# A limit of two tiles on GpSimd's row transfers, and sixteen semaphores for the sent rows

## What was changed

Ahead of each tile (two transfers), GpSimd waits until the tile two turns earlier in its order, sent or fetched, has landed. For that each sent tile signals on one of 2 x 8 semaphores instead of one of four per image; SyncE and VectorE wait on eight where they waited on one.

```diff
+MOVING = 2
-        s_sent = [sem(f"rows_sent{i}") for i in range(4)]
+        s_sent = [sem(f"rows_sent{i}") for i in range(2 * TILES)]
...
# SyncE, load_block; VectorE waits in the same form before it writes xf_tok
-                        sp.wait_ge(s_sent[n % 4], 256 * (n // 4 + 1))
+                        for t in range(TILES):
+                            sp.wait_ge(s_sent[n % 2 * TILES + t], 32 * (n // 2 + 1))
...
# GpSimd, send
-                    in_=xf_tok[:, n % XF_RING, t, :], in_offset=None).then_inc(s_sent[n % 4], 16)
+                    in_=xf_tok[:, n % XF_RING, t, :], in_offset=None).then_inc(s_sent[n % 2 * TILES + t], 16)
...
+            def room(turn):
+                if turn < MOVING:
+                    return
+                _, n, t, back = moves[turn - MOVING]
+                if back:
+                    k = n * TILES + t
+                    pool.wait_ge(s_fetched[k % YG_RING], 32 * (k // YG_RING + 1))
+                else:
+                    pool.wait_ge(s_sent[n % 2 * TILES + t], 32 * (n // 2 + 1))
+            moves = sorted([(at(n, POOL_SLOT["send"]) + SEND_STEP * (2 * t + 1), n, t, False)
+                            for n in range(BATCH) for t in range(TILES)] +
+                           [(FETCH_SLOT[n][2 * t + 1], n, t, True) for n in range(BATCH) for t in range(TILES)])
+            turn_of = {(n, t, back): k for k, (_, n, t, back) in enumerate(moves)}
...
                         if g == at(n, POOL_SLOT["send"]) + SEND_STEP * i:
+                            if i % 2 == 0:
+                                room(turn_of[n, i // 2, False])
                             send(n, i)
                         if g == FETCH_SLOT[n][i]:
+                            if i % 2 == 0:
+                                room(turn_of[n, i // 2, True])
                             fetch(n, i)
```

More of the change, by code:

```diff
@@ L791, in attention @@
                         if n >= XF_RING:
-                            dve.wait_ge(s_sent[(n - XF_RING) % 4], 256 * ((n - XF_RING) // 4 + 1))
+                            for t in range(TILES):
+                                dve.wait_ge(s_sent[(n - XF_RING) % 2 * TILES + t], 32 * ((n - XF_RING) // 2 + 1))
                     for t in range(h * HT, (h + 1) * HT):
```

## The program it belongs to

```python
x = x + conv_attention(ln_c(x))            # 4 heads of 32, linear attention, rmsnorm
t = to_tokens(x)                           # (16, 1024, 128)
xf = ln_t(t)
probs = softmax(xf @ gate_w + gate_b)
top2_vals, top2_idx = top_k(probs, 2)      # cw: the two weights per token
for w1, bb1, w2, bb2, we in experts:       # 128 -> 256 -> 128
    acc += we[:, None] * (gelu(xf @ w1 + bb1) @ w2 + bb2)
x = from_tokens(t + acc)
```

## Where the time went without the edit

| what | value |
|---|---|
| median of 3 executions | 935.64 us (935.25 to 936.39) |
| the profiled execution | 934.55 us, span 932.8 us |
| busy PE, POOL, DVE, ACT | 673.8, 601.6, 535.9, 519.6 us |
| sends L484 on POOL, 256 | 263.6 us |
| fetches L498 on POOL, 256 | 248.6 us |
| share of the chain that ended last: POOL, PE, DVE | 30%, 19%, 15% |

### Profiler output for the unedited kernel

How to read it: one execution, slowest core, us unless ns; L and a number is a source line. 1 busy time by engine, 2 the same in 40 slices (tenths; PEclk the granted TensorE clock), 3 DMA queues, 4 the chain that set the end, 5 groups by cost and what they waited for, 6 DMA issues and landing times.

```text
span 932.8 us, 15264 instructions
## 1 busy us (share of the span) xinstructions
PE 673.8 (72%) x3979; PEld 567.3 (61%) x3979; DVE 535.9 (57%) x1839; ACT 519.6 (56%) x1382; POOL 601.6 (64%) x602
## 2 busy tenths in 40 slices
PE   5564528788968797878887796869788867778600
PEld 3442417677757685768675775758576756667500
DVE  3586964757567575766675756857486545122211
ACT  1333326746656574848575674758474836356532
POOL 1107677161676787687877787677767777777274
PEclk9767769989989999889989797989998998899955
DMA  7300227567657668576767675757856686889522
GB/s 171 109 23 28 76 91 215 168 209 207 202 180 200 211 205 264 167 213 206 222 204 233 186 230 179 224 175 221 254 173 188 203 261 211 247 243 316 178 76 67
DMA packets 120862, 173.44 MB, mean 186 GB/s; under 512 B 20792, under 2 KB 82888, under 8 KB 120776
## 3 DMA queue, kind: packets, MB, share of 16 engines
q1 hardware_dynamic: 103352, 138.65, 48.4%
q0 software_dynamic: 16384, 33.59, 12.3%
q10 hardware_dynamic: 1040, 0.21, 0.2%
HBM read 112.86 MB, written 62.14 MB: 188 GB/s over the span
## 4 chain that ended last, share of the span: by engine, by line
POOL 30%; PE 19%; DVE 15%; issue 13%; DMA 9%; ACT 9%; SPq 2%; POOLq 0%; DVEq 0%; ACTq 0%
POOL rows_in L484 16%; POOL y_rows L498 7%; DMA y_rows<-rows_out,row_back 5%; PE ab L993 5%; PE y_ps L1058 4%; PE h_ps L1048 4%; POOL r_rms L469 3%; POOL r L473 2%; DMA rows_out<-yb 2%; PE ab L981 2%; PE ab L968 2%; POOL r L463 2%; DVE bn L687 2%; DMA xb<-rows_in 2%; ACT L544 2%
## 5 line engine op out<-in xcount | busy, mean ns | idle before, releaser
L484 POOL DMA_INDIRECT rows_in<-xf_tok,row_of x256 | 263.6, 1030 | 145.2 <-issue 74.0
L498 POOL DMA_INDIRECT y_rows<-rows_out,row_back x256 | 248.6, 971 | 94.7 <-issue 77.4
L1058 PE MATMUL y_ps<-wb,hid 128*128 128x128 f32 x1472 | 213.4, 292 | 84.8 <-DVE yb L932 65.3
L1058 PEld LDWEIGHTS y_ps<-wb,hid 128*128 128x128 f32 x1472 | 201.0, 205 | 111.0 <-issue 53.3
L1048 PE MATMUL h_ps<-xt,wb 128*128 128x256 f32 x736 | 206.6, 407 | 0.0
L594 ACT ACTIVATE hid<-h_ps,wb 128x256 f32<-128x256 f32 x368 | 159.4, 481 | 56.7 <-PE h_ps L1048 56.5
L932 DVE TENSOR_TENSOR yb<-y_ps,wb 128x256 f32<-128x256 f32 x184 | 77.2, 419 | 145.6 <-PE y_ps L1058 143.6
L1048 PEld LDWEIGHTS h_ps<-xt,wb 128*128 128x128 f32 x736 | 139.7, 208 | 20.7
L588 ACT ACTIVATE xt<-t_ps 128x256 f32<-128x256 f32 x184 | 71.8, 390 | 121.5 <-PE t_ps L1039 121.1
L581 ACT ACTIVATE y_rows<-y_rows,share 128x128 f32<-128x128 f32 x256 | 89.6, 410 | 65.1 <-DMA y_rows<-rows_out,row_back 65.0
L539 ACT ACTIVATE qkv<-ab,r 128x392 f32<-128x392 f32 x128 | 74.7, 589 | 84.0 <-PE ab L981 62.5
(11 more groups left out here) (165 smaller groups left out, 929.1 us busy)
## 6 DMA issues: line engine op xcount, KB each, us to landing
wb<-experts SPq DMA_DIRECT2D x184, 321.0 KB, 4.2
xb<-rows_in SPq DMA_DIRECT2D x184, 128.0 KB
rows_out<-yb SPq DMA_DIRECT2D x184, 128.0 KB
rows_in<-zeros SPq DMA_DIRECT2D x78, 128.0 KB, 2.3
x_sb<-in_x_dram SPq DMA_DIRECT2D x16, 512.0 KB, 3.9
out_dram<-out_sb SPq DMA_DIRECT2D x32, 256.0 KB, 2.5
rows_in<-xf_tok,row_of POOLq DMA_INDIRECT x256
y_rows<-rows_out,row_back POOLq DMA_INDIRECT x256, 3.9
```

The costliest lines, as they stand in the source:

```text
L484: pool.indirect_dma_start(out=rows_in[group_of(n) % 2], out_offset=bass.IndirectOffsetOnAxis(ap=row_of[:, n % X1_RING, k, t:t + 1], axis=0 ...
L498: pool.indirect_dma_start(out=y_rows[:, r, k, :], out_offset=None, in_=rows_out[p % OUT_BUFS][0:BLOCKS[p] * ROWS, :], in_offset=bass.Indir ...
L1058: last = pe.matmul(y_ps[:, i * P:(i + 1) * P], hid[:, q % 2, k, i * P:(i + 1) * P], wb[:, r, HIDDEN + k * CH:HIDDEN + (k + 1) * CH], start ...
```

## A guess before measuring

The prediction took GpSimd, issuing all row transfers, as close to the bound from first fetch to last send. Of 46 us lost with nothing absorbed, about half remains: 22 us more, 957.6 us, range 933 to 990.

## Timing with the edit

The edit cost 4.1% of the run time.

With the change the kernel takes 974.29 us (median of 10, 968.62 to 979.86) against 936.49 us before (median of 10 on the same chips): a ratio of 1.0412, interval 1.038 to 1.0444, or 38 us more. The profiled execution took 978.29 us, 43.7 us more than the profiled one of the kernel before; its span is 976.5 us. In this kernel the send is L486, the fetch L500, the first power L465 and the third L475.

The account below looks back on a forecast made before the run.

Parts of the forecast that it names:

- GpSimd close to being the bound between the first fetch and the last send: From about 267 us to 804 us GpSimd, issuing every row transfer in program order, nearly sets the time.
- 0.55 us lost per two tiles, 46 us in all with nothing absorbed: In GpSimd's transfer loop, median tile frees its place at 5.55 us against 5.0 us; 4.4 us per image, 10.5 images.
- About half would be absorbed, above all by 4.8 us left over per image: GpSimd's spare time per image, and small operations between transfers, take up about half the loss, leaving 22 us.
- Sixteen semaphores cost almost nothing: On SyncE and VectorE, splitting the semaphores adds a few met waits and should cost almost nothing.
- Little loss in the tail: In the tail, landings near the fast end (3.85 us with the second transfer's start) hide under 5.0 us of issuing.
- The strongest way to no loss: Sends land near 2.6 us, fewer transfers shorten other landings, GpSimd's waits fall into idle time: about 934 us.

## Review

### Why the prediction was right in direction and short in size

The prediction forecast 22 us more, 957.6 us; the kernel took 974.29 us, 38 us more. The main cause is shown: GpSimd, whose one program issues all row transfers, stands still until the tile two turns back has landed, 48.0 us beyond its usual gaps between the first fetch and the last send (in profiled executions that differ by 43.7 us). With the limit lifted and the sixteen semaphores kept the kernel took 938.33 us, not told from the 935.15 us of the kernel before on the same chip (ratio 1.0014, interval 0.9982 to 1.0046). With the limit at three tiles, so that nearly all of the same waits are met when they are reached, it took 938.32 us. With the waits for sent tiles alone it took 966.21 us (2.97%, 28 us, by the ratio), with those for fetched tiles alone 946.68 us (1.08%, 10 us).

- **GpSimd close to being the bound between the first fetch and the last send: right.** The last send moved from 804.1 to 846.0 us, and the rest of the program, from there to the end, took 130.5 us against 128.7 us.
- **0.55 us lost per two tiles, 46 us in all with nothing absorbed: the sum came near, its make-up was not right.** The prediction let a tile's place come free 5.55 us after the tile began (1.25 us to its second transfer, 4.3 us of landing), against 5.0 us that issuing two tiles takes anyway. The trace has 48.0 us of new idle time on 360 transfers (90 pairs of tiles) in the stretch, 0.53 us per pair. But that is what remained after the small operations between transfers had given the landings part of their time; how much they gave no view shows. The 4.3 us came from a view in which 24 of 128 landings are known. Sends landed in 3.5 us at the median; fetches in 4.1 us where 35 of 179 are known, and in 3.5 us in the kernel with waits for fetched tiles alone, where 110 of 178 are. The forecast also left out the 0.27 us from a landing to the next issue. By a median of 3.5 us a pair of tiles would lose next to nothing: 1.25 + 3.5 + 0.27 = 5.02 us, against 5.0 us. Yet waits for sends were 31.7 of the 48.0 us. They come from the slow landings, up to 6.1 us; a quick landing, down to 2.2 us, gives nothing back, since GpSimd can't issue sooner than it does. That the sum came out near 46 us was in part luck: an overcharge for the typical transfer stood against the slow ones that a median does not show.
- **About half would be absorbed, above all by 4.8 us left over per image: wrong, and this is the step that failed.** The 4.8 us were the 51.0 us of an image less one stretch of 46.1 us without a pause. That stretch, 499.80 to 545.94 us, holds only 14 of an image's 16 sends. From one image's first power to the next, with all 16 sends and 16 fetches between them, GpSimd worked 48.8 us without a pause in the kernel before:

```profile
492.99 1.68 POOL r L463
...
541.80 1.68 POOL r L463
```

So 2.2 us were left, and not 4.8. The waits of GpSimd before the change agree: 23.8 us in seven waits for VectorE's statistics of the next image, 2.3 us per image over 10.5 images, and 4.8 us in four other gaps in the whole stretch. And little of it was given back: with the change the wait for the statistics shrank by only 5.4 us, to 18.4 us. A likely reason is that the statistics belong to an image whose own work hangs on the same loop, and so come later when GpSimd is late; that is argued from the order of the chain, not isolated by a run. The 48.0 us of new waits lengthened the stretch from the first fetch to the last send by 40.1 us: about a sixth was absorbed, where half was forecast. With the measured 5.4 us taken off in place of half, the forecast would have been 935.64 + 46 - 5.4 = 976 us.

- **Sixteen semaphores cost almost nothing: right,** within the 0.5% that the run with the limit lifted can tell. A cost of 3 us, by which its median lies above the kernel before, is not excluded.
- **Little loss in the tail: right, by another way in part.** The prediction let landings near 2.6 us hide under the 5.0 us of issuing. For the last two images the fetches landed in 2.6 us at the median and GpSimd went through them in 39.1 us (39.5 us before). Ahead of them, 14 waits for landings with 14.0 us fell into the time in which GpSimd had waited 17.0 us for the last blocks to be stored; 7.9 us of that wait are left.
- **The strongest way to no loss, fewer transfers under way shorten the landings: it did not come about.** Without a limit sends landed in 3.7 us and fetches in 4.1 us at the median in this stretch, with three tiles in 3.5 and 3.6 us, with two in 3.5 and 4.1 us. Each is a median of the part of the transfers whose landing is known, and no shortening shows.

The Trainium skill, in "DMA: Bandwidth & Descriptors", section "Anatomy of one DMA — SWDGE (gpsimd) path", gives the time of one DMA from this engine as about 2.0 us plus its bytes over 436 GB/s, most of the fixed part being the wait until the target confirms the write. What the fixed part is made of no run here shows. For 128 rows of 512 bytes the Trainium skill's formula gives an estimate of 2.15 us. The quickest sends here, 2.2 us, agree; the medians of 3.5 to 4.1 us among the other traffic do not. The cost came from the slower landings, up to 6.1 us.

### What to carry to other kernels

A limit on transfers under way costs nothing where issuing that many transfers takes longer than the issue, the landing and the wake-up (0.27 us here) that the limit waits for. In this kernel three tiles take 7.5 us to issue and the limit is free; two take 5.0 us and it costs 4%. Price such a limit by the slow landings among the kernel's own traffic and not by the median, since only the excess counts and a quick one pays nothing back. And before idle time is counted as room for a delay, look up in the waits how much of it there is, over a stretch that holds a whole period's work, and whether what ends it would be late too.

### What the runs showed of the hardware that was not expected

Fewer transfers under way did not visibly land sooner. At the median sends and fetches of 64 KB each took 3.7 and 4.1 us with no limit, 3.5 and 3.6 us with at most three tiles, 3.5 and 4.1 us with at most two, where the landing is known for only part of the transfers. The same instructions of GpSimd, some 390 between the first fetch and the last send, took 404.5 to 410.1 us of busy time in the six traces: an issue is mostly 0.95 us, but now and then about 2 us. TensorE's mean granted clock between the first fetch and the last send fell from 0.90 to 0.87 of full speed, with its busy time there at 441.9 us after 428.5 us; the account of GpSimd's time closes without it, and no run here separates it.
